# Diagonals of the third and fourth layers: one product over a broadcast identity, or four scalar-column products of a half-precision identity

### What does this kernel compute?

```python
def _L2_attn_ref(x, w_qkv, w_out):
    ...
    q, k, v = (to_heads(q), to_heads(k), to_heads(v))
    scale = 1.0 / math.sqrt(HEAD_DIM)
    logits = jnp.einsum('bhsd,bhtd->bhst', q, k) * scale
    mask = jnp.tril(jnp.ones((S, S), dtype=bool))
    neg_inf = jnp.finfo(jnp.float32).min
    logits = jnp.where(mask, logits, neg_inf)
    probs = jax.nn.softmax(logits, axis=-1)
    probs = probs * mask.astype(probs.dtype)
    out = jnp.einsum('bhst,bhtd->bhsd', probs, v)
    ...
```

### Which lines change?

The single product over an identity and a column, both broadcast to four blocks, becomes four products of a half-precision identity, each with one column of `nmax4` as its per-partition scalar and 1/16 as an immediate. The last of them signals. The half-precision identity is copied once in setup. The second layer's diagonals are left as they are.

```diff
+        ident16h = sb("ident16h", [P, P], HALF)
...
+            dve.tensor_copy(ident16h[:, :], ident[:, :])
...
                     nmax_made.wait(dve, stage, i, p)
-                    dve.scalar_tensor_tensor(
-                        out=diag2[:, p % 2, :, :, :].rearrange("p q h c -> p (q h) c"),
-                        in0=ident[:, :].rearrange("p (o c) -> p o c", o=1).broadcast_to([P, 4, P]), scalar=1.0 / 16,
-                        in1=nmax4[:, p % 2, :].rearrange("p (a o) -> p a o", o=1).broadcast_to([P, 4, P]),
-                        op0=ALU.mult, op1=ALU.mult).then_inc(diag_made.sem, 1)
+                    for n in range(4):
+                        ins = dve.tensor_scalar(diag2[:, p % 2, n // 2, n % 2, :], ident16h[:, :], nmax4[:, p % 2, n:n + 1],
+                                                1.0 / 16, ALU.mult, ALU.mult)
+                    ins.then_inc(diag_made.sem, 1)
```

### What did one profiled run look like?

The page is one execution under the profiler, slowest core; times in us unless marked ns, Lnnn a source line. Parts: engine busy times, 40 slices in busy tenths (PEclk is TensorE's granted clock), DMA queues, the critical chain, the costliest instruction groups (busy, mean ns, idle before and its releaser), DMA issues.

```text
span 2596.6 us, 65873 instructions
## 1 busy us (share of the span) xinstructions
PE 2019.9 (78%) x23246; PEld 1394.1 (54%) x23247; DVE 1908.6 (74%) x4031; ACT 1377.8 (53%) x2794; POOL 723.5 (28%) x674
## 2 busy tenths in 40 slices
PE   1543679999999788815888887863899999998993
PEld 0213346666666566714555554543566666665662
DVE  2236667878788788866999998766677777776775
ACT  0231346767677655502766666430566666665552
POOL 0012685545455333323300000340720000000552
PEclk9775889999999999965988987885899998998997
DMA  8900012000000011220200000120100000000224
GB/s 226 168 0 0 26 37 72 2 3 3 3 2 2 10 48 49 61 73 15 85 2 2 2 2 5 48 64 12 51 18 2 2 2 2 2 2 10 63 62 124
DMA packets 109664, 88.07 MB, mean 34 GB/s; under 512 B 11240, under 2 KB 95816, under 8 KB 109424
## 3 DMA queue, kind: packets, MB, share of 16 engines
q1 hardware_dynamic: 97840, 60.82, 9.8%
q0 software_dynamic: 11584, 23.91, 2.7%
HBM read 45.26 MB, written 39.43 MB: 33 GB/s over the span
## 4 chain that ended last, share of the span: by engine, by line
PE 48%; DVE 28%; issue 12%; POOL 6%; ACT 3%; DMA 2%; DVEq 1%; SPq 1%; ACTq 0%; POOLq 0%
PE duo L1020 11%; PE mo L1020 10%; PE misc L1020 9%; PE acc L1020 6%; PE ob L1020 6%; DVE v L1969 4%; PE pt L1020 4%; DVE nmax L1958 3%; POOL slot_rows L623 2%; DVE nmax L2077 2%; DVE v L1802 2%; DVE nmax L1957 1%; DVE v L1794 1%; DVE region L2080 1%; DVE qT L1961 1%
## 5 line engine op out<-in xcount | busy, mean ns | idle before, releaser
L662 POOL DMA_INDIRECT results<-probT,dest_no x202 | 210.7, 1043 | 1158.5 <-ACT probT L701 1121.9
L637 POOL TENSOR_TENSOR v<-v 128x512 f16<-128x512 f32 x256 | 290.7, 1157 | 299.0 <-DVE region L2080 298.3
L1020 PE MATMUL ob<-wm,v 128*128 128x9 f16 (+1 forms) x5856 | 254.9, 180 | 72.8 <-DVE v L1969 48.9
L1020 PEld LDWEIGHTS ob<-wm,v 128*128 128x128 f16 x5856 | 222.6, 97 | 130.7 <-DVE v L1969 74.0
L903 ACT ACTIVATE v<-mo 128x384 f32<-128x384 f32 x352 | 174.2, 495 | 166.8 <-PE mo L1020 91.8
L961 ACT ACTIVATE v<-mo 128x512 f32<-128x512 f32 x256 | 153.4, 599 | 204.1 <-PE mo L1020 138.0
L1969 DVE TENSOR_TENSOR v<-v 128x768 f16<-128x768 f32 x256 | 243.5, 951 | 11.8 <-ACT v L904 11.8
L2077 DVE TENSOR_REDUCE nmax<-duo 128x2 f32<-128x512 f32 x256 | 164.8, 685 | 87.9 <-PE duo L1020 87.8
L1020 PE MATMUL duo<-kT,wm 128*128 128x256 f16 x1212 | 172.7, 279 | 55.0 <-DVE kT L1790 29.2
L1957 DVE TENSOR_REDUCE nmax<-duo 128x2 f32<-128x256 f32 x256 | 107.7, 421 | 133.6 <-PE duo L1020 132.8
L1020 PE MATMUL mo<-qT,kT 64*128 64x256 f16 (+1 forms) x2240 | 202.3, 274 | 0.0
(11 more groups left out here) (277 smaller groups left out, 4642.8 us busy)
## 6 DMA issues: line engine op xcount, KB each, us to landing
prob<-slot_rows SPq DMA_DIRECT2D x101, 130.0 KB
qT<-results SPq DMA_DIRECT2D x40, 256.0 KB, 3.1
slot_rows<-prob SPq DMA_DIRECT2D x4, 1300.0 KB, 18.6
slot_rows<-prob SPq DMA_DIRECT2D x4, 1235.0 KB, 20.1
xd<-in_L_ffn_w_dram SPq DMA_DIRECT2D x2, 2048.0 KB, 12.4
results<-probT,dest_no POOLq DMA_INDIRECT x202
slot_rows<-xd,slot_no POOLq DMA_INDIRECT x160, 2.3
x<-in_L_attn_x_dram SPq DMA_DIRECT2D x8, 256.0 KB, 4.6
```

What stands on the lines that cost most here:

```text
L637: pool.tensor_tensor(p16[:, p % 2, h, 1, :], p32[:, h, :], p16[:, p % 2, h, 0, :], ALU.subtract)\
L662: pool.indirect_dma_start(out=results[layer], out_offset=bass.IndirectOffsetOnAxis(ap=dest_no[:, 2 * b + t:2 * b + t + 1], axis=0), in_=y_ ...
L1020: return pe.matmul(dst, lhsT, rhs, start=start, stop=stop)
```

### How fast was the old version?

| | before |
|---|---|
| median of 3 runs | 2604.55 us (2601.78 to 2605.08) |
| the profiled execution | 2598.39 us, span 2596.6 us |
| TensorE busy (matmul) | 2019.9 us, 78% |
| VectorE busy | 1908.6 us, 74% |
| ScalarE busy | 1377.8 us, 53% |
| GpSimd busy | 723.5 us, 28% |
| chain that ended last | PE 48%, DVE 28%, issue 12% |
| the product of the diagonals (DVE L1961), 256 times | 177.2 us, 692 ns each |

### What happened to the run time?

Run time went up by 0.77%.

| | before | after |
|---|---|---|
| median, 5 runs each | 2601.78 us (2600.28 to 2605.08) | 2619.18 us (2615.81 to 2638.03) |
| ratio, 95% interval | | 1.0077 [1.0043, 1.0110] |
| profiled execution, span | 2598.39, 2596.6 us | 2638.03, 2636.2 us |
| third layer's attention, first maxima to last reciprocal | 388.7 us | 407.2 us |
| fourth layer's attention, first maxima to last reciprocal | 544.1 us | 553.1 us |

The kernel became 17.4 us slower by the medians; the ratio, which is taken over all runs and not over the medians, comes to 20 us.

A forecast was written before the change was run, and what follows sets the result against it. VectorE was taken to set the third layer's pace and TensorE the fourth's. Four products for 0.61 us removed, over 128 steps with 0.92 on the path, gave +7 to +23 us, likeliest +4: 2609 us, range 2590 to 2627.

The forecast's parts named there:

- the setup copy: In setup, one more copy, the half-precision identity, was put at under 1 us.
- The price of four products: Per third-layer attention step, four 128x128 products with column pointers replace 0.61 us: 0.80 us at double rate, 0.67 at quadruple.
- quadruple rate: Half-precision source and result, an estimate no row shows: 133 + 34 = 167 ns per product, +0.06 us per step.
- double rate: One-source form at about 0.54 ns an element: 133 + 68 = 201 ns per product, +0.19 us per step.
- Which layer pays: Only the third layer's attention counted, VectorE busy 299.96 of 325 us; in the fourth, VectorE work has slack.
- The sum over the steps: Third layer's attention: added time per step over 128 steps, 0.92 of it on the path, +7 to +23 us; likeliest +4.
- The other side: Pointer's load hides under the product ahead, four products take 0.4 us, kernel about 2583 us; faster by over 0.2%: 0.25.
- The pointer's part: About 65 ns of the 133 ns fixed per product; without it four at quadruple rate take 0.4 us, stage loses 25 us.
- the side forecast: Whole kernel slower by over 0.2%, chance 0.38, against 0.37 for within 0.2% and 0.25 for faster.

### Why the prediction came out as it did

**The main cause.** The kernel became slower because VectorE's added time in the third layer lengthened TensorE's waits, and the clock granted to TensorE was then 0.50 instead of 1.00 in the 32-bit projections of all seven chunks that have any, instead of two (two to four in five traces with the old product). This is the largest part of the loss, by estimate about half. With the products changed in the third layer alone the ratio was 1.0077, that of the whole change. With four matmuls added in one step of sixteen to fill TensorE's wait, and the products as changed, it was 1.0023, and the third layer's attention went back from 407.2 to 391.6 us with more matmuls than before. With the same matmuls added to both kernels the difference was 10.6 us instead of 17.4 by the medians, or 20 by the ratio. What remains is the plain length of the added VectorE time (8.2 us of the third layer's stage), the setup copy (5 us) and a few microseconds in the fourth layer; these come from single traces and add up only roughly.

**The price of four products: right.** The prediction put them at 167 ns each if half-precision source and result bring quadruple rate, 34 ns for 128 elements, 0.06 us a step more than the old product. No row of the kernel before shows that rate, and as a term of the sum it was the author's guess. The kernel after shows it: the products run at a pace of 164 ns, and the next instruction starts 0.66 us after the first instead of 0.61. Products of the same form, one column pointer and one immediate over 128x128, stand in its setup with a 32-bit source and result:

```profile
22.79 0.35 DVE L1604 TENSOR_SCALAR prob<-prob,tsum 128x128 f32<-128x128 f32 x1
23.05 0.34 DVE L1606 TENSOR_SCALAR prob<-prob,tsum 128x128 f32<-128x128 f32 x1
```

They take 346 and 341 ns, those of half precision 249 in the median. That is some 95 ns less, of the 129 ns that the prediction counted for 128 elements at single rate, and leaves about 34, an estimate from these numbers and a quarter of the 129. Nearly all of the 249 ns is fixed, as the prediction had it: a 32-bit product of two elements with a column pointer takes 229 ns in the median of the kernel before, and the 20 ns for 126 more elements are below the 34 ns too. Both are far from the 68 ns of double rate.

**Which layer pays: right in the main.** The prediction counted the third layer alone, where VectorE sets the pace, and put the fourth at nothing, as VectorE has slack there. With the products changed in the fourth layer alone the ratio was 1.0023, no different from adding the identity alone. Slack is not free, though: the fourth layer's attention took 546.5 to 553.1 us in the three traces with four products there and 539.4 to 544.2 us in the seven without, some 3 us more by the medians of these groups.

**The sum over the steps: wrong in size.** The prediction multiplied the added VectorE time by 128 steps and 0.92, +7 us at quadruple rate, and took +4 as likeliest. The stage grew by 18.5 us between the two traces, 0.145 us a step for 0.05 us added, and by 15.3 us against the mean of five traces with the old product. What the sum left out is that a wait of TensorE can have a price of its own in the matmuls behind it: 2.3 us in each chunk that falls, 5 x 2.3 = 11.5 us, beside about 7 us of plain length. The row that the prediction read for this layer had a mean granted clock of 0.91, so low-clock stretches were there to be seen, and the sum had no term for them. An old product with a two-element copy behind it, which delays VectorE by 0.06 to 0.07 us, cost 1.0096 with the same setup: size, not form. The traces show two levels of the clock, 1.10 us for a pair of projection matmuls at a granted 1.00 and 2.05 us for the same pair at 0.50.

**The setup copy: wrong.** The prediction gave it under 1 us. The copy itself is that short (0.22 us in the timeline), but as one more instruction in VectorE's program it makes the second layer's experts 5 us longer (224.7 us instead of 219.6 with the copy alone, 219.6 with its buffer alone). This is about a quarter of the loss. In that stage one small product, which mostly takes 0.23 us, takes 0.46 to 0.47 us nearly every second time. Why is open: the place of the loop in VectorE's program is all that the copy changes for it, and no run shows the mechanism.

**The other side,** four products in 0.4 us with the pointer's load hidden, did not come: they took 0.66 us to the next instruction. A two-element copy without a pointer costs VectorE 0.06 to 0.07 us between independent instructions, these products 164 ns each, of which the elements take some 20 to 34 ns. The pointer's part of about 65 ns fits the two-element products of the kernel before, 229 ns with a column pointer and 161 without (medians); how much of it stands in the 164 ns is not isolated by a run.

The measured 2619.18 us lies inside the range of 2590 to 2627 us, on the side forecast, but that the range held is partly luck. Its upper part stood for products at double rate, +23 us, and they did not run at it. The loss of 17 us was over twice the +7 us that the prediction's own sum gives for the rate they did have, and it was made up by a clock term and a fourth layer that the sum did not have, and a setup copy that it had as under 1 us. The likeliest value of 2609 was 10 us low; it stood on a median of 2604.55 us for the kernel before, which five runs put at 2601.78, so the change itself was forecast 13 us too small.

### What carries over to other kernels?

Where one engine sets the pace and TensorE waits for it in every step, look at what TensorE does right behind these waits and at which granted clock. Here 0.05 us more per step put four costly matmuls of a chunk at a granted clock of 0.50 (3.76 us), and a handful of repeated cheap matmuls in the wait took them back to 1.00 (1.96 us). Where this differs from one execution to the next, count it over several traces before reading one pair. Here a broadcast product split into four with a scalar column gained a faster rate for the elements (some 34 ns for 128 instead of 129) and paid four times a fixed part of some 130 ns, by estimate the pace of 164 ns less the elements; the two nearly cancelled (0.66 us against 0.61). When a change adds an instruction far from where it should matter, measure the addition by itself before pricing the rest.

### What did the runs show of the hardware that was not expected?

- TensorE's clock stood at an edge in the third layer. With the old product, two to four of seven chunks had their projections at the low clock (granted 0.50, in one chunk 0.57) in five executions. With 0.05 us more of VectorE per step it was seven of seven in both executions traced, and with four added matmuls in one step of sixteen none, in either kernel. The wait directly ahead (0.89 us in six of the seven chunks of after, 0.84 us in six of before) does not tell the outcome alone: 0.84 us stood ahead of both, and one chunk fell behind 0.59 us.
- One VectorE instruction added in setup, at about 24 us of the span, lengthened a stage that begins at 905 us by 5.1 us, and by about 5 us in every kernel traced that had it, by doubling the time of one small product nearly every second time.
- A VectorE copy of two elements that nobody waits for costs its engine 0.06 to 0.07 us when it stands between independent instructions, though its record says 0.16 us.
